# Taking the last attention step of an attention and mixture-of-experts kernel apart and placing its groups between the first expert slots

**Profile.** The page is one execution under the profiler, slowest core; times in us unless marked ns, Lnnn a source line. Parts: engine busy times, 40 slices in busy tenths (PEclk is TensorE's granted clock), DMA queues, the critical chain, the costliest instruction groups (busy, mean ns, idle before and its releaser), DMA issues. The chain is left out here.

```text
span 461.5 us, 10197 instructions
## 1 busy us (share of the span) xinstructions
PE 383.5 (83%) x2287; PEld 296.6 (64%) x2288; DVE 350.5 (76%) x1383; ACT 234.7 (51%) x585; POOL 253.1 (55%) x376
## 2 busy tenths in 40 slices
PE   2786878888598788886779788999999999999980
PEld 1354566556376556654558666888888878887870
DVE  3468889999779999999767856777676777676760
ACT  3576666666467677654256333444444444444430
POOL 6145357777766777666743656455444455354531
PEclk9989989999889999999789999999999999999995
DMA  9811111222212211100210211111111121111100
GB/s 248 242 47 48 32 41 57 69 66 66 72 47 70 70 42 48 42 26 18 56 38 19 61 48 49 47 48 50 35 47 47 54 59 50 38 43 43 37 23 6
DMA packets 36885, 25.96 MB, mean 56 GB/s; under 512 B 4711, under 2 KB 34792, under 8 KB 36848
## 3 DMA queue, kind: packets, MB, share of 16 engines
q1 hardware_dynamic: 31840, 16.69, 13.5%
q0 software_dynamic: 4192, 8.66, 5.5%
q10 hardware_dynamic: 816, 0.20, 0.3%
HBM read 16.40 MB, written 9.33 MB: 56 GB/s over the span
## 5 line engine op out<-in xcount | busy, mean ns | idle before, releaser
L518 POOL DMA_INDIRECT out_dram<-outb,rowin x67 | 67.3, 1005 | 106.4 <-DVE outb L1127 83.9
L468 POOL DMA_INDIRECT sorted_rows<-row,place x64 | 63.2, 988 | 45.1 <-issue 28.2
L1108 DVE TENSOR_TENSOR hl<-bank,hh 128x512 fp32r<-128x512 f32 x67 | 46.3, 691 | 48.3 <-ACT hh L669 48.0
L1357 PE MATMUL bank<-wds,hh 128*128 x268 | 73.6, 326 | 1.0 <-DVE outb L1127 1.0
L1306 PE MATMUL bank<-wguh,yh 128*128 x134 | 65.0, 485 | 0.0
L563 ACT ACTIVATE probs<-negs,negmax 128x512 f32<-128x512 f32 (+1 forms) x64 | 35.9, 561 | 46.9 <-DVE negmax L705 45.1
L1116 DVE SCALAR_TENSOR_TENSOR hid<-act_g,rowin,bank 128x256 f32<-128x256 f32 x134 | 57.8, 473 | 2.1 <-PE bank L1308 2.0
L658 ACT ACTIVATE yh<-bank 128x128 fp32r<-128x128 f32 x67 | 18.6, 277 | 79.2 <-PE bank L1319 79.2
L663 ACT ACTIVATE act_g<-bank 128x512 f32<-128x512 f32 x67 | 40.0, 598 | 33.9 <-PE bank L1308 33.9
L1185 PE MATMUL bank<-probsT,xn 128*128 128x512 f32 (+3 forms) x128 | 47.0, 473 | 11.9 <-ACT probsT L570 11.7
L1357 PEld LDWEIGHTS bank<-wds,hh 128*128 128x128 f32 x268 | 51.7, 193 | 4.2 <-issue 1.2
(11 more groups left out here) (159 smaller groups left out, 881.0 us busy)
## 6 DMA issues: line engine op xcount, KB each, us to landing
rowin<-sorted_rows SPq DMA_DIRECT2D x67, 68.0 KB, 1.8
xin<-in_L_attn_x_dram SPq DMA_DIRECT2D x16, 256.0 KB, 3.0
xres<-in_L_attn_x_dram SPq DMA_DIRECT2D x16, 256.0 KB, 2.9
out_dram<-outb,rowin POOLq DMA_INDIRECT x67, 2.3
wgu<-in_L_ffn_gate_w_dram SPq DMA_DIRECT2D x4, 256.0 KB, 6.1
wgu<-in_L_ffn_up_w_dram SPq DMA_DIRECT2D x4, 256.0 KB, 6.0
wd<-in_L_ffn_down_w_dram SPq DMA_DIRECT2D x4, 256.0 KB, 6.1
sorted_rows<-row,place POOLq DMA_INDIRECT x64, 2.3
```

What stands on the lines that cost most here:

```text
L468: nc.gpsimd.indirect_dma_start(out=scratch, out_offset=bass.IndirectOffsetOnAxis(ap=place[n.buf][:, i:i + 1], axis=0), in_=row[n.buf][:, i ...
L518: nc.gpsimd.indirect_dma_start(out=out_d.rearrange("b s d -> (b s) d"), out_offset=bass.IndirectOffsetOnAxis(ap=rowin[s.buf][:, TOKEN:TOKE ...
L1108: nc.vector.tensor_tensor(hl[n.buf % 2][:, :], ps_ht[:, :], hh[n.buf % 2][:, :].bitcast(F32), ALU.subtract).then_inc(hl_done, 1)
L1357: last = nc.tensor.matmul(ps_out[:, 0:2 * D], hi, wdc, start=c == 0, stop=c == NC - 1)
```

**Old kernel.**

| what | us |
|---|---|
| median of 3 runs (lowest to highest) | 463.76 (462.89 to 465.05) |
| the profiled execution's own time | 463.38 |
| its span in the trace | 461.5 |
| TensorE (PE) busy | 383.5 (83%) |
| VectorE (DVE) busy | 350.5 (76%) |
| ScalarE (ACT) busy | 234.7 (51%) |
| GpSimd (POOL) busy | 253.1 (55%) |

**Task.**

```python
x = x + attention(layernorm(x), W)          # x: 16 batches x 512 tokens x 128
x = x + experts(layernorm(x), macro_w, micro_w, gate_w, up_w, down_w)

def attention(x, W):                        # q, k, v = x @ W
    scores = where(triu(q @ k.T / sqrt(1)) == 0, -9e15, triu(q @ k.T / sqrt(1)))
    return softmax(scores) @ v
...
def experts(x, ...):                        # 4 groups of 2 experts, FFN width 256
    macro = sigmoid(x @ macro_w)            # the best group of a token
    micro = sigmoid(x @ micro_w)            # both experts of that group, normalised
    h = silu(x @ gate_w) * (x @ up_w)
    return sum over experts of weight * (h @ down_w)
```

**Patch.** The last attention step (k = 17) goes. Its groups, and what was left of batches 13 to 15, stand in the tail functions, at chosen slots. The first table covers the first 11 batches and 41 slots. Gate and up use one PSUM bank each in place of two, for all slots, and wait for the reader of the slot before. For the first 8 slots the down product shares bank 0 with the transposed tile. On TensorE the transpose of the next tile stands behind the gate matmuls.

```diff
-    STEPS = [list(range(-2, 6)), (2, 4), list(range(12, B + 2))]
-    EARLY = 12
+    STEPS = [list(range(-2, 6)), (2, 4), list(range(12, B + 1))]
+    EARLY = 11
...
+    SHARED = 8
...
-        ps_y, ps_g, ps_u, ps_ht, ps_out = bank[0], bank[1:3], bank[3:5], bank[5], bank[6]
+        ps_y, ps_g, ps_u, ps_ht = bank[0][:, 0:P], bank[2], bank[3], bank[5]
...
+        def out_bank(s):
+            return bank[0][:, P:P + 2 * D] if shares_bank(s) else bank[6][:, 0:2 * D]
...
# POOL
             for s in range(2):
                 normalise(Turn(R2, 0, s))
-            scatter(Turn(R1, 0, B - 3))
-            deviations2(Turn(R1, 0, B - 1))
+            deviations2(Turn(R1, 0, B - 2))
+            residual(Turn(R1, 0, B - 1))
...
-                if s == 4:
+                if s == 0:
+                    scatter(Turn(R1, 0, B - 3))
+                if s == 3:
+                    deviations2(Turn(R1, 0, B - 1))
+                if s == 7:
                     scatter(Turn(R1, 0, B - 2))
-                if s == 9:
+                if s == 12:
                     scatter(Turn(R1, 0, B - 1))
...
# ScalarE
             def tail(s):
+                if -1 <= s <= 2:
+                    copy_probsT(Turn(R1, 0, B - 1), s + 1)
                 if s == 1:
+                    copy_x2T(Turn(R1, 0, B - 2))
+                if s == 3:
+                    copy_zT(Turn(R1, 0, B - 1))
+                    exp_logits(Turn(R1, 0, B - 2))
+                if s == 7:
                     copy_x2T(Turn(R1, 0, B - 1))
-                if s == 2:
+                if s == 10:
                     exp_logits(Turn(R1, 0, B - 1))
...
# VectorE
-                if isinstance(k.trip, int) and k.off == B:
+                if isinstance(k.trip, int) and k.off == B - 1:
                     first_slots()
...
+            def new_rows(n):
+                softmax_reciprocal(n)
+                live_reciprocal(n)
+                note_tokens(n)
+                for i in range(NT):
+                    new_x(n, i)
+                for i in range(NT):
+                    stats2(n, i)
+                for i in range(NT):
+                    meanvar_2(n, i)
+
             def tail(s):
+                for n, begin in ((B - 3, -1), (B - 2, 6), (B - 1, 11)):
+                    if begin <= s <= begin + 2:
+                        for part in range(2 * (s - begin), min(2 * (s - begin) + 2, 5)):
+                            route_part(Turn(R1, 0, n), part)
                 if s == 0:
                     for i in range(NT):
+                        norm2(Turn(R1, 0, B - 2), i)
+                if s == 5:
+                    new_rows(Turn(R1, 0, B - 1))
+                if s == 6:
+                    for i in range(NT):
                         norm2(Turn(R1, 0, B - 1), i)
-                if 1 <= s <= 5:
-                    route_part(Turn(R1, 0, B - 2), s - 1)
-                if 6 <= s <= 10:
-                    route_part(Turn(R1, 0, B - 1), s - 6)
-                if s == 11:
+                if s == 14:
                     last_ends()
...
# TensorE
                 if slot_live(s, 0):
                     pe.wait_ge(yl_done, s.count(1, 1))
                     g = loaded[isinstance(s.trip, int), s.off] = group_of(s)
+                if slot_live(s, 0):
+
+                    b = s.buf % 2
+                    if s.has(1):
+                        pe.wait_ge(silu_done, s.count(1, 0))
+                    split_matmul(ps_g[:, :], yh[b][:, :], yl[b][:, :],
...
                 if slot_live(s, -1):
                     n = s + 1
                     pe.wait_ge(yn_done, n.count(1, 1))
-                    nc.tensor.transpose(ps_y[:, 0:P], yn[n.buf][:, :], ident[:, :]).then_inc(yT_ready, 1)
...
+                    if slot_live(s, 3) and shares_bank(s - 3):
+                        pe.wait_ge(out_done, (s - 3).count(1, 1))
+                    nc.tensor.transpose(ps_y, yn[n.buf][:, :], ident[:, :]).then_inc(yT_ready, 1)
...
                 if slot_live(s, 0):
-                    split_matmul(ps_u[b][:, :], yh[b][:, :], yl[b][:, :],
+                    if s.has(1):
+                        pe.wait_ge(h_done, s.count(EPG, 0))
+                    split_matmul(ps_u[:, :], yh[b][:, :], yl[b][:, :],
...
             def tail(s):
+                last = Turn(R1, 0, B - 1)
+                if 0 <= s <= 3:
+                    weigh(last, s)
+                if -1 <= s <= 2:
+                    transpose_probs(last, s + 1)
+                if s == 0:
+                    positions(last - 2)
                 if s == 1:
-                    transpose_x2(Turn(R1, 0, B - 1))
+                    transpose_x2(last - 1)
                 if s == 2:
-                    logits(Turn(R1, 0, B - 1))
-                if s == 3:
-                    pe.wait_ge(exp_done, B)
-                    positions(Turn(R1, 0, B - 2))
-                if s == 8:
-                    positions(Turn(R1, 0, B - 1))
-                if s == 10:
+                    logits(last - 1)
+                if s == 4:
+                    attend(last)
+                if s == 7:
+                    transpose_x2(last)
+                    positions(last - 1)
+                if s == 9:
+                    logits(last)
+                if s == 12:
+                    positions(last)
+                if s == 13:
                     count_all()
```

More of the change, by code:

```diff
@@ L73, in preln_attention_moe_kernel @@
     TAIL_SLOTS = 18
-    assert B == 16 and NT == 4 and R1 * 5 + 1 == B and SLOTS == 67 and FIRST == 45
+    SHARED = 8
+    assert B == 16 and NT == 4 and R1 * 5 + 1 == B and SLOTS == 67 and FIRST == 41
     scratch = nc.dram_tensor("sorted_rows", [ROWS, RW], F32).ap()
@@ L303, in attention_steps, with shares_bank, probsT_bank @@
                 step(Turn(R1, 0, k))
+        def out_bank(s):
+            return bank[0][:, P:P + 2 * D] if shares_bank(s) else bank[6][:, 0:2 * D]
+        def shares_bank(s):
+            return isinstance(s.trip, int) and s.off < SHARED
+        def probsT_bank(n, m):
+            return ps_pt[0] if isinstance(n.trip, int) and n.off == B - 1 else ps_pt[m % 2]
         def x2T_bank(n):
-            return ps_m if isinstance(n.trip, int) and n.off == B - 1 else ps_tr
+            return ps_o if isinstance(n.trip, int) and n.off >= B - 2 else ps_tr
         def live(k, late):
@@ L376, in _ @@
             for r in range(R1):
-                sp.wait_ge(scattered[r], 16 * NT * (EARLY // R1))
+                sp.wait_ge(scattered[r], 16 * NT * ((EARLY - 1 - r) // R1 + 1))
             for r in range(R2):
@@ L490, in step @@
                     deviations1(k + 2)
-                if live(k, 4) and not (isinstance(k.trip, int) and k.off == B + 1):
+                if live(k, 4):
                     scatter(k - 4)
@@ L569, in copy_probsT @@
                 w = S - m * P
-                nc.scalar.activation(probsT[m][:, 0:w], ps_pt[m % 2][:, 0:w], ACT.Copy).then_inc(pT_done, 1)
+                nc.scalar.activation(probsT[m][:, 0:w], probsT_bank(n, m)[:, 0:w], ACT.Copy).then_inc(pT_done, 1)
             def copy_x2T(n):
@@ L657, in step2 @@
                         act.wait_ge(u_ready, (n - 2).count(1, 1))
-                    nc.scalar.activation(yh[n.buf % 2][:, :], ps_y[:, 0:P], ACT.Copy).then_inc(yh_done, 1)
+                    nc.scalar.activation(yh[n.buf % 2][:, :], ps_y, ACT.Copy).then_inc(yh_done, 1)
                 if slot_live(s, 0):
@@ L662, in step2 @@
                         act.wait_ge(h_done, (s - 2).count(EPG, EPG))
-                    nc.scalar.activation(act_g[s.buf % 2][:, :], ps_g[s.buf % 2][:, :], ACT.Silu).then_inc(silu_done, 1)
+                    nc.scalar.activation(act_g[s.buf % 2][:, :], ps_g[:, :], ACT.Silu).then_inc(silu_done, 1)
                 if slot_live(s, 1):
@@ L1080, in route_part @@
                     place_rows(n)
+            def new_rows(n):
[8 more added lines that the diff above has]
+                    meanvar_2(n, i)
             def tail(s):
+                for n, begin in ((B - 3, -1), (B - 2, 6), (B - 1, 11)):
+                    if begin <= s <= begin + 2:
+                        for part in range(2 * (s - begin), min(2 * (s - begin) + 2, 5)):
+                            route_part(Turn(R1, 0, n), part)
                 if s == 0:
                     for i in range(NT):
-                        norm2(Turn(R1, 0, B - 1), i)
-                if 1 <= s <= 5:
-                    route_part(Turn(R1, 0, B - 2), s - 1)
-                if 6 <= s <= 10:
-                    route_part(Turn(R1, 0, B - 1), s - 6)
-                if s == 11:
+                        norm2(Turn(R1, 0, B - 2), i)
[3 more added lines that the diff above has]
+                    for i in range(NT):
+                        norm2(Turn(R1, 0, B - 1), i)
+                if s == 14:
                     last_ends()
-                if s == 12:
+                if s == 15:
                     last_tiles()
-                if s == 13:
```

(52 more changed lines are left out.)

**Estimate beforehand.** It took TensorE's waits in the last attention step's engine-to-engine chain as removable, and the silu-to-hid chain as without slack. 463.76 - 8.7 + 6.3 + 1.0 + 0.5 = 462.9 us, 8 times in 10 between 456 and 468.

**Outcome.** Change in run time: +2.4%.

The changed kernel takes 474.06 us (median of 4 runs, 472.54 to 476.84) against 463.76 us before: a ratio of 1.0238, 95% interval 1.0199 to 1.0276. Its profiled execution has a span of 471.4 us, 9.9 us more than before.

What follows compares the result with a forecast made beforehand.

Steps and rivals of the forecast that it cites:

- a gain of 8.7 us at the start: Between last attention steps and first expert slots: dropping the step as a stage brings the first gate to 225.6 us.
- 6.3 us of TensorE work that comes back: Expert slots: the removed step's matmuls, 6.8 us at full clock, return there, about half a microsecond filling a yl wait.
- 1.0 us for VectorE: Some slots between 240 and 300 us: VectorE's added rows, normalisation and routing make hid late, less TensorE's covered gaps.
- 0.5 us for the new order: All slots: yh ahead of the silu delays the chain to hid by up to 0.3 us, partly covered by the transpose.
- The bank waits are met by then: Expert slots: waits on PSUM banks were taken as already met, with no time added to the sum.
- The way to the other side that was named: All 67 slots: the delayed chain costs 0.08 us each, 5.4 us instead of 0.5, giving 467.8 us.

**Why the prediction was wrong.**

The prediction was 462.9 us, 456 to 468; the measured time is 474.06 us, 2.4% slower than before. Its sum was a gain of 8.7 us at the start, 6.3 us of TensorE work that comes back, 1.0 us for VectorE, 0.5 us for the new order. The main cause of the outcome is that the change brought three waits into the first 20 expert slots: TensorE waited for the second slot table, for a PSUM bank that two tiles share, and for a yl behind lumps of VectorE's work. The forecast let the slots grow by 7.3 us (6.3 and 1.0); the first 20 grew by 18.72 us, from 70.04 to 88.76 us, twice the gain ahead of them. The three were taken away one after the other. The ratio to the kernel before was 1.0238 with all three, 1.0144 with the wait for the table put off, 1.0075 with a bank of its own for the down product on top, and 1.0019 with VectorE's work handed out over more slots as well.

- **The start was right.** The forecast put the first gate matmul at 225.6 us, from about 234.3; it started at 224.97 us instead of 234.32 us. What the first slot table cost in the step to which it moved was not measured by itself.
- **No term for the second slot table: the largest miss.** The change moves VectorE's last piece of that table from slot 14 to slot 17, and TensorE's wait for it stays at the end of slot 17. TensorE stood still for 2.97 us, and in the 5.44 us behind that the granted clock was 0.50, after 1.00 ahead of the pause, with matmuls of 0.63 us in place of 0.39 us. With that wait alone put off until just ahead of slot 25 the kernel took 469.39 us, 4.7 us less (4.4 us by the ratios). The Trainium skill, "TensorE: Matmul & The Clock Gate", Part 1, says that the array runs at one of two levels, 1.2 or 2.4 GHz, by how busy it has been; the trace agrees: the matmuls of 0.63 us stand right behind the pause, and with the pause taken out they are gone from there.
- **"The bank waits are met by then" was wrong for bank 0.** The forecast gave the waits that come with fewer PSUM banks no price. For the single banks of gate and up that held: no idle time of TensorE over 0.15 us in the first 20 slots is put down to them, and the late slots are no longer for them (139.45 us with one bank each, 139.80 us with two). But where the down product and the transposed tile share bank 0, the transpose has to wait for the out rows of three slots before, and these are not done when it is due. Even in a late slot of the kernel before they end (399.05 us) 0.21 us behind the gate (398.84 us), in its timeline:

```profile
398.44 0.40 PE L1308 MATMUL bank<-wguh,yl 128*128 x1
...
398.76 0.29 DVE L1127 TENSOR_TENSOR outb<-bank,outx 128x128 f32<-128x128 f32 x1
```

  And with the wait the transpose, yh, silu, hh, hl, hid and the next out rows form a loop of 3.77 us, longer than the 2.9 us of a slot, so the wait makes itself late. The order and the shared bank alone, put into the kernel before, made it 1.0% slower (468.23 us); the two were not taken apart in the first slots. In the changed kernel, where VectorE's lumps hold some of the same slots, a bank of its own from slot 2 gave 2 to 3 us: 471.73 us alone, which is not clear of the noise, and 466.95 us together with the moved wait, which is. The shared columns do not overlap; the wait is there because of the bank. The Trainium skill, "PSUM — Partial Sum Buffer", section "PSUM bank collisions raise a hardware error", says that two engines must not be in one bank and quadrant at once, at other columns too, and that semaphores should guard the bank; no run here left the guard out, so the runs show only its price.
- **VectorE's term of 1.0 us was mis-sized.** It was taken from the engine's free time between 240 and 300 us as a whole. But the last batch's new rows stand in one slot, and routing and normalisation in the next, ahead of the yl that the next gate needs: with the other two waits eased one gate still waited 2.08 us for it. Handed out over slots 4 to 8, on top of the other two edits, the same work gave 464.22 us in place of 466.95 us. So this term was at least 2.6 us.
- **TensorE's moved work was about right.** With all three waits eased, the time is that of the kernel before (ratio 1.0019, interval 0.9996 to 1.0041): the gain at the start is then taken by the moved work, the order and what waits are left. TensorE's busy time in the first 20 slots is then 69.94 us at a mean clock of 0.95, after 62.39 us at 0.96 before. That is 7.55 us more, or, as an estimate with each time weighted by its clock, some 6.5 us at full clock, against the 6.3 us forecast. In the changed kernel the same slots had 74.30 us of it at 0.90: another 4.36 us for the same matmuls, which goes with the slower clock.
- **The order cost 1.4 us and not 0.5 us** from slot 20 on; the kernel before with the same order and the shared bank lost 1.6 us there, where only the order differs. The way to the other side that was named, 0.08 us in every slot, was thus the right place at about 0.03 us, but not the reason for the outcome.

**What to carry to other kernels.**

When work moves, look for every wait that stands at a fixed place in a program and was met because its producer was early: here a producer that moved three slots later turned one into a stop of 2.97 us, and the slow clock behind it cost nearly as much again. A wait for another engine's read, put in because two tiles now share a bank, has to be judged as a loop: add up the whole turn and compare it with the slot. And free time of an in-order engine is worth something only slot by slot: here a lump of some 3 us on VectorE, ahead of the one result that the next slot needs, made TensorE wait 2.08 us.

**What was not expected of the hardware.**

A pause of 2.97 us on TensorE cost more than itself: the two slots behind it and the pause together took 11.66 us from transpose to transpose, and 6.25 us without it, so about 2.4 us were lost beyond the pause (5.41 less 2.97), at a granted clock of 0.72 between 300 and 312 us where it was 1.00 without the pause. Not every pause did that: behind the wait of 1.79 us in the changed kernel the clock was 0.50 as well (256.50 to 259.20 us), but behind the wait of 2.08 us in the kernel with the moved wait and the bank of its own it stayed at 1.00 (255.11 to 258.20 us).
